# The row sums of the last attention's exponentials, split between GpSimd and VectorE

## What was changed

In the last attention alone, GpSimd adds keys 0 to 31 and keys 32 to 63 of each head into a new tile of half the size, and VectorE sums those 32 numbers per head. The new operation stands in GpSimd's list between the spreading of tile i+3 and `share` of tile i-1; VectorE's sum now waits for it. The order of VectorE's own list stays as it was.

```diff
@@ attend
+        half = [st.sb(f"half{p}", [128, 16, S // 2]) for p in range(2)] if halved else None
+        half_done = st.sem("half_done") if halved else None
...
             for i in R:
                 if there(i + 3) and i + 3 >= prepared:
                     spread_keys(i + 3)
                 if beside:
                     beside(pool, i)
+                if halved and there(i):
+                    pool.wait_ge(prob_done, i + 1)
+                    if i >= 2:
+                        pool.wait_ge(total_done, i - 1)
+                    nc.gpsimd.tensor_tensor(half[i % 2][:], prob[i % 4][:, :, 0:S // 2], prob[i % 4][:, :, S // 2:S], ALU.add).then_inc(half_done, 1)
                 if there(i - 1):
                     share(i - 1)
...
             def sum_up(t):
-                dve.wait_ge(prob_done, t + 1)
-                nc.vector.tensor_reduce(total[t % 2][:], prob[t % 4][:], AX.X, ALU.add).then_inc(total_done, 1)
+                if halved:
+                    dve.wait_ge(half_done, t + 1)
+                else:
+                    dve.wait_ge(prob_done, t + 1)
+                nc.vector.tensor_reduce(total[t % 2][:], half[t % 2][:] if halved else prob[t % 4][:], AX.X, ALU.add).then_inc(total_done, 1)
@@ head_attention
-           ..., next_norm, **read)
+           ..., next_norm, halved=not masked, **read)
```

More of the change, by code:

```diff
@@ L989, in attend @@
 def attend(nc, core, name, score, value, output, mix_scale, spread, keys, prepared, next_norm, sets=1, loads=(), read=None,
-           on_act=None, on_dve=None, beside=None, apart=False):
+           on_act=None, on_dve=None, beside=None, apart=False, halved=False):
     KEEP = 12
@@ L1780, in head_attention @@
     attend(nc, core, name, score, lambda t, m: values[:, t, m], output, 1.0,
-           lambda out, t: spread_heads(nc, core, queries.kT, out, t), queries.ring, 1 if masked else 4, next_norm, **read)
+           lambda out, t: spread_heads(nc, core, queries.kT, out, t), queries.ring, 1 if masked else 4, next_norm, halved=not masked, **read)
 def l2_attention(nc, core):
```

## The program it belongs to

```python
def _L3_xattn_ref(query, key, value, Wq, bq, Wk, bk, Wv, bv, Wo, bo):
    ...
    Q = (query @ Wq + bq).reshape(B, S, H, dk).transpose(0, 2, 1, 3)
    K = (key @ Wk + bk).reshape(B, S, H, dk).transpose(0, 2, 1, 3)
    V = (value @ Wv + bv).reshape(B, S, H, dk).transpose(0, 2, 1, 3)
    scores = jnp.einsum('bhqd,bhkd->bhqk', Q, K) / np.sqrt(dk).astype(np.float32)
    attn = jax.nn.softmax(scores, axis=-1)
    out = jnp.einsum('bhqk,bhkd->bhqd', attn, V)
    out = out.transpose(0, 2, 1, 3).reshape(B, S, D)
    return out @ Wo + bo
...
x = x + _L3_xattn_ref(_layernorm(x, axis=-1), ctx_1024, ctx_1024, ...)
x = x + _L3_ffn_ref(_layernorm(x, axis=-1), ...)
```

## Where the time went without the edit

| what | value |
|---|---|
| median of three runs | 974.25 us (972.37 to 974.35) |
| the profiled execution | 974.86 us, span 973.1 us |
| busy over the span: TensorE, VectorE, ScalarE, GpSimd | 840.0, 720.4, 576.8, 425.0 us |
| the last attention's tiles | about 866 to 936 us of the span |
| its VectorE groups (x16): row sum, largest, shift, inverse | 1.21, 1.21, 0.96, 0.25 us each |
| its ScalarE groups of one tile: 12 heads, 4 heads | 0.845 us in one instruction, 0.91 us in four |
| ScalarE's table load behind the last exponentials | 1.28 us, at 928.30 us |

### Its profile

How to read it: one execution, slowest core, us unless ns; L and a number is a source line. 1 busy time by engine, 2 the same in 40 slices (tenths; PEclk the granted TensorE clock), 3 DMA queues, 4 the chain that set the end, 5 groups by cost and what they waited for, 6 DMA issues and landing times. The chain is left out here.

```text
span 973.1 us, 28543 instructions
## 1 busy us (share of the span) xinstructions
PE 840.0 (86%) x11467; PEld 628.9 (65%) x11467; DVE 720.4 (74%) x1700; ACT 576.8 (59%) x1328; POOL 425.0 (44%) x284
## 2 busy tenths in 40 slices
PE   5677997999289996799878999999999998978988
PEld 3455555887157766345557787878787877744567
DVE  5895767988745545898885858677686859889974
ACT  5563435677235553677776475765748483347874
POOL 4012303873067773696005333342616253619810
PEclk9798999999689998999978999999999999999999
DMA  7420001200611123000100101010110100000001
GB/s 225 131 88 1 1 1 65 117 2 1 238 44 53 50 53 103 0 2 2 55 1 3 29 4 29 4 29 4 29 29 5 30 2 4 3 2 1 2 2 44
DMA packets 27998, 36.16 MB, mean 37 GB/s; under 512 B 7163, under 2 KB 21820, under 8 KB 27102
## 3 DMA queue, kind: packets, MB, share of 16 engines
q1 hardware_dynamic: 22174, 27.92, 8.9%
q0 software_dynamic: 2496, 5.12, 1.9%
q10 hardware_dynamic: 3200, 1.31, 0.5%
HBM read 27.06 MB, written 7.27 MB: 35 GB/s over the span
## 5 line engine op out<-in xcount | busy, mean ns | idle before, releaser
L2222 DVE TENSOR_TENSOR soft_outs<-soft_expert_ps,soft_bias 128x512 f32<-128x512 f32 x128 | 87.3, 689 | 77.2 <-PE soft_expert_ps L1940 75.4
L1940 PE MATMUL soft_expert_ps<-soft_W,soft_slots 128*32 128x128 f32 x4096 | 126.4, 276 | 2.2 <-DVE soft_outs L2222 2.2
L1940 PEld LDWEIGHTS soft_expert_ps<-soft_W,soft_slots 128*32 128x32 f32 x4096 | 109.8, 111 | 21.4 <-issue 21.2
L2032 ACT ACTIVATE soft_slots<-soft_slot_ps 128x512 f32<-128x512 f32 x128 | 69.3, 595 | 65.1 <-PE soft_slot_ps L1926 65.1
L1043 POOL TENSOR_TENSOR l_prob<-l_prob,l_inv 128x1024 f32<-128x1024 f32 x48 | 91.4, 1904 | 32.6 <-DVE l_inv L1197 31.9
L2117 POOL TENSOR_TENSOR l_ring<-l_ring,soft_inv 128x1024 f32<-128x1024 f32 x15 | 35.0, 2363 | 104.0 <-DVE soft_inv L2215 54.6
L1887 PE MATMUL soft_slot_ps<-phi,xnT 128*128 128x256 f32 x256 | 69.7, 410 | 7.8 <-ACT soft_spread L2020 4.7
L1954 PE MATMUL soft_mix_ps<-soft_outs,soft_combT 128*32 128x128 f32 x2048 | 67.9, 273 | 2.2 <-DVE soft_acc L2238 2.2
L2117 POOL TENSOR_TENSOR soft_spread<-soft_spread,soft_inv 128x1024 f32<-128x1024 f32 x16 | 37.3, 2366 | 70.7 <-DVE soft_inv L2215 70.7
L1182 DVE TENSOR_REDUCE l_under<-l_score 128x16 f32<-128x1024 f32 x48 | 58.0, 1209 | 12.9 <-PE l_score L1266 7.5
L1887 PEld LDWEIGHTS soft_slot_ps<-phi,xnT 128*128 128x128 f32 x256 | 48.1, 202 | 19.7 <-issue 6.1
(11 more groups left out here) (471 smaller groups left out, 2123.6 us busy)
## 6 DMA issues: line engine op xcount, KB each, us to landing
moe_w<-in_moe_W SPq DMA_DIRECT2D x2, 2048.0 KB, 10.0
soft_W<-in_soft_W SPq DMA_DIRECT2D x16, 256.0 KB, 2.8
kept<-early SPq DMA_DIRECT2D x1, 2048.0 KB, 6.2
l_keys<-in_moe_b SPq DMA_DIRECT2D x1, 2048.0 KB, 8.9
l_asked<-kept SPq DMA_DIRECT2D x1, 2048.0 KB, 13.3
x_tok<-in_x SPq DMA_DIRECT2D x4, 256.0 KB, 4.1
ctxT<-in_ctxT SPq DMA_DIRECT2D x1, 1024.0 KB, 7.3
moe_rows<-xn_tok SPq DMA_DIRECT2D x4, 256.0 KB, 3.5
```

What stands on the lines that cost most here:

```text
L1940: last = nc.tensor.matmul(expert_ps[c][32 * j:32 * j + 32, h, tt, :], slots[u % 3][:, h, tt, 128 * c + 32 * j:128 * c + 32 * j + 32], W[i ...
L2032: last = nc.scalar.activation(slots[u % 3][:, h], slot_ps[h][:], ACT.Copy)
L2222: nc.vector.tensor_tensor(outs[u % 3][:, c].rearrange("p h t d -> p (h t) d"), expert_ps[c][:].rearrange("p h t d -> p (h t) d"), bias[i % ...
```

## Expected

GpSimd's full list was taken to bound the last attention: 2.3 us at the start plus 12.8 for eleven tiles, cut to some 14 by share 15, less 1 to 2 at the end, gives 12.3 more: 986.5 us, range 983 to 990.

## Measured

Slower: a run takes 1.4% more time than it did.

The changed kernel took 988.06 us (median of 7, 986.42 to 988.75) against 973.94 us for the kernel before (median of 8): 14.1 us slower, ratio 1.0144 with a 95% interval of 1.0133 to 1.0156. The profiled execution took 987.27 us with a span of 985.5 us, 12.4 us more than the span before; in this pair of traces the attention begins about 1.8 us earlier after the change (869.28 against 871.07 us). The change does not act ahead of this start, and over the six traces of this case it lies between 868.66 and 871.07 us with the changed and the unchanged kernels mixed, so positions are read against the attention's own start and not against the span's.

The account below looks back on a forecast made before the run.

Parts of the forecast that it names:

- Which engine sets the pace: Last attention, keys being spread: GpSimd's full list sets about 4.87 us a tile, and VectorE's gain turns into idle time.
- The addition's size: GpSimd's new 512-column addition in the last attention: 1.16 us more a tile, 12.8 us over eleven tiles.
- The start: First half-sum stands ahead of tile 4's spreading: share 0 starts near 876.2, 2.3 us later than 873.90.
- The last four tiles: No spreading left: GpSimd needs 3.0 to 3.4 us a tile; the delay goes from 15.1 to some 14 us.
- What comes back at the end: Around share 15: ScalarE's 1.28 us table load and first statistics fall before it, giving back 1 to 2 us.

## Afterwards

### Why the prediction was right, and which of its terms were off

The main cause: in the last attention GpSimd had no gap in its list while it spread keys, so the new addition, 1.23 us from its start to the next operation's, lengthened eleven intervals between shares (GpSimd's multiplications of a tile by its inverse sums) from 3.71 to 4.94 us, 13.5 of the 14.1 us. With the addition kept on GpSimd but its result read by nobody, and VectorE summing all 64 numbers as before, the kernel took 988.40 us against 988.06 us for the whole change. That run shows the cause; the longer way of the sum through two engines is not it, and shows only in the last four tiles, with 0.7 us.

- Which engine sets the pace. The prediction said that GpSimd and VectorE are both full (20.00 and 19.62 of 20 us busy) and that the work moves onto the one that can't take it. The runs bear it out from both sides. With VectorE's sums halved and nothing added on GpSimd, shares 0 to 11 took 40.87 us against 40.86 before. With GpSimd relieved of most of its spreading the same change took 972.84 us, no more than the kernel before (973.49 us). The kernel before with the same relief took 973.58 us, and its sixteen shares the same 53.9 us from first to last: VectorE alone would have held that pace too.
- The addition's size. Forecast 1.16 us a tile from one operation of the same width elsewhere in the kernel, which the prediction took for an addition; it is a subtraction, and it runs over 65 partitions. Measured 1.23 us from start to start, so eleven tiles cost 13.5 us where 12.8 were forecast. The Trainium skill ("GPSIMD Engine Reference", section 4.1) advises VectorE for elementwise adds and calls GpSimd about two times slower where there are two inputs. No run here has the same addition on both engines, so that factor is not shown. In the Trainium skill ("GPSIMD Engine Reference", section 3.1) such an addition of 2048 columns takes 4497 ns, which by columns makes an estimate of 1124 ns for 512; the trace has 1272 ns of busy time, 13% more.
- The start. The first addition stands ahead of a spreading that used to run while GpSimd waited; forecast 2.3 us, measured 2.46 (from the first exponentials to the first share 5.29 us, before 2.83).
- The last four tiles, where no keys are spread. The prediction had the delay shrink from 15.1 to about 14 us there; it shrank by 0.53 us only (12.53 us, before 13.06), because two additions waited 1.07 and 0.22 us for exponentials. That these stand behind the turned tile was seen in the prediction; its price was put too low. What it left out is the longer way of the sum: with the addition read by nobody the two waits were 0.37 and 0.23 us and these tiles took 11.85 us, 1.2 us less than before, about what was forecast.
- What comes back at the end. The prediction had ScalarE's table load of 1.28 us and the next norm's first statistics fall ahead of the last share and no longer behind it, which gives back 1 to 2 us (1.7 in the sum); measured 1.24: the next norm's first turn followed share 15 after 5.30 us, before 6.54. It does hang on the table load: from that load to the turning of tile 15 it is 3.60 us in both traces (928.30 to 931.90 before, 940.70 to 944.30 after), and the load came 0.48 us after share 15 had started before, 0.76 us ahead of it after.

The four terms make 2.46 + 13.50 - 0.53 - 1.24 = 14.19 us. The sum of the prediction was 12.3: all four were off in the same direction (the costs too low, what comes back too high), the addition most (0.7 us), then the last tiles (0.6), the end (0.5) and the start (0.2). The measured 988.06 us lies between the 983 and 990 us of the forecast.

What VectorE's saving is worth was also tested alone: 968.92 us against 973.49, 4.6 us faster; in its trace the attention is 3.4 us shorter, 3.3 us of it from share 11 to share 15 (9.75 us, before 13.06), where no keys are spread and GpSimd waits for VectorE's inverses. My expectation for that run was 1 to 3 us, too little: VectorE's lead at the end of the spreading lets three shares follow each other without a pause. In the changed kernel this lead is not there, since its sums wait 21.2 us in all for GpSimd's additions.

### What to carry to other kernels

Before work goes from a full engine to another, read the other's busy time in that very stretch: GpSimd is busy 44% of this kernel's span and 100% of the stretch in which the work landed on it. Two engines that are full side by side hide each other; taking work off one of them shows its worth only where the other has a gap, here in the last four tiles. The Trainium skill ("Perfetto Trace Analysis", section "Optimizing Scalar/DVE Operations") says that work of a saturated VectorE may go to ScalarE or even GpSimd but that moving it between VectorE and GpSimd might not help, for the port that they share; this case agrees with the outcome, but no slowing by a shared port shows in it: GpSimd's share took 1.90 us both beside a VectorE that was busy for 19.65 of 20 us (the kernel before with little spreading) and beside one at 12.65 (the changed kernel), and the addition took 1.27 us (at 922.75) while VectorE sat idle for 1.71 us waiting for it.

### What the runs showed of the hardware

GpSimd's price per column was not one number: the addition of two tiles took 1272 ns for 512 columns (2.5 ns each), the multiplication by an inverse spread over 64 columns 1904 ns for 1024 (1.9 ns each), and the spreading, where it was cut to 128 columns, 0.40 us (3.1 ns each). Whether the operation or the layout of its operands makes the difference was not tried. Scaling the multiplication by columns would give 0.95 us for the addition, a quarter too little.

After the change TensorE's granted clock fell twice for a while, 0.83 on average from 880 to 900 us; before, these 20 us ran at 1.00. Busy time by stretch of the changed kernel:

```profile
core 0: us, PE busy (x) PEld busy (x) DVE busy (x) ACT busy (x) POOL busy (x), PEclk, DMA share, GB/s
876.00:880.00 4.00, 2.69 (x32) 1.44 (x32) 2.07 (x3) 3.10 (x10) 4.00 (x4) 1.00 0.02 4
880.00:884.00 4.00, 2.53 (x16) 1.30 (x16) 2.57 (x4) 1.83 (x4) 4.00 (x3) 0.77 0.00 0
884.00:888.00 4.00, 4.00 (x45) 2.25 (x41) 2.98 (x4) 2.33 (x8) 4.00 (x3) 0.81 0.00 0
888.00:892.00 4.00, 1.80 (x33) 0.92 (x25) 2.47 (x5) 1.74 (x6) 4.00 (x4) 1.00 0.00 0
892.00:896.00 4.00, 4.00 (x28) 1.98 (x24) 2.04 (x5) 3.13 (x8) 4.00 (x3) 0.57 0.00 0
896.00:900.00 4.00, 3.14 (x41) 1.65 (x36) 2.59 (x3) 2.67 (x7) 4.00 (x4) 1.00 0.02 4
```

At 0.57 on average the engine ran most of those 4 us at 1.2 GHz, the lower of its two levels. Ahead of the first fall it had been busy 2.69 of 4.00 us, ahead of the second 1.80. It cost no time that the shares show: GpSimd stayed busy for 4.00 of every 4.00 us, and the shares stayed 4.94 us apart (894.32 to 899.26). Why the clock fell was not tried.
